# Second scan stage of an eight-image state-space model: one 1024-wide PSUM buffer and a new order of work

## What was changed

The second scan stage gets functions of its own on every engine. Two PSUM banks become one 1024-wide buffer `pp`; the block scale, the projections, the step-size polynomial and the output of an image pass through it in turn. State 3 is now formed by VectorE and state 15 by GpSimd. Each pair of states is one window `w`: TensorE issues in it the spread of a B row, at most one projection, and one sum of a pair, two windows behind its product. The output of an image is projected two bodies later, with its weights in a buffer of its own. The second half of z is projected from the shifted copy of the input, on the other 64 rows. Two loads of the last stage share a semaphore.

```diff
+POOL_1 = (1, 5, 7, 9, 11, 13, 15)
+DVE_1 = tuple(s for s in range(NS) if s not in POOL_1)
...
-            xp = [sb(f"xin{p}", [P, 4 + L], to=st) for p in range(2)]
+            xp = [sb(f"xin{p}", [P, 8 + L], to=st) for p in range(2)]
...
+            wout = [sb(f"wout{p}", [P, C], to=st) for p in range(2)]
...
+        pp = psum[:, 6:8, :]
+        pp_flat = pp.rearrange("p a b -> p (a b)")
...
@@ GpSimd @@
+                def block_in(m):
+                    if not (m.k is None and m.c < 2):
+                        pool.wait_ge(ph.x_mm, 2 * (m.n - 1))
+                    pool.wait_ge(ph.rstd, m.n + 1)
+                    nc.gpsimd.tensor_tensor(xp[m.par][0:C, 4:4 + L], R[:, bass.ds(m.image * L, L)], rstd, ALU.mult).then_inc(ph.xp, 1)
+                def body(q, first, left):
+                    if first:
+                        block_in(q)
+                        block_in(q + 1)
+                        input_term(q, 0)
+                    for k in range(NS // 2):
+                        if k == 0 and not first and left > 0:
+                            block_in(q + 1)
+                        product(q, k)
+                        if k < 6:
+                            input_term(q, k + 1)
+                        if k == 6 and left > 0:
+                            input_term(q + 1, 0)
...
@@ ScalarE @@
+                def square_in(m):
+                    act.wait_ge(ph.post_ev, m.n + 1)
+                    if not (m.k is None and m.c == 0):
+                        act.wait_ge(ph.sc_mm, m.n)
+                    nc.scalar.activation(square, R[:, bass.ds(m.image * L, L)], ACT.Square).then_inc(ph.sq, 1)
+                def scale_out(m):
+                    wait(act, ph.xp, m.n)
+                    act.wait_ge(ph.sc_mm, m.n + 1)
+                    nc.scalar.activation(rstd, pp_flat[0:C, :], ACT.Ln, bias=eps_c[0:C, :]).then_inc(ph.sc_ev, 1)
+                    act.wait_ge(ph.sc_ev, m.n + 1)
+                    nc.scalar.activation(rstd, rstd, ACT.Exp, scale=-0.5).then_inc(ph.rstd, 1)
+                def z_out(m):
+                    act.wait_ge(ph.z_mm, m.n + 1)
+                    wait(act, ph.dtu, m.n)
+                    nc.scalar.activation(raw[:, 1, :], pp_flat, ACT.Copy).then_inc(ph.z_ev, 1)
+                def x_out(m, h):
+                    act.wait_ge(ph.x_mm, 2 * m.n + h + 1)
+                    nc.scalar.activation(raw[:, 0, h * HL:(h + 1) * HL], pp[:, h, :], ACT.Identity,
+                                         bias=wpre[m.par][:, ph.col["conv_b"]:ph.col["conv_b"] + 1]).then_inc(ph.x_ev, 1)
+                def silus(m):
+                    act.preload_act_table_set(SILU)
+                    act.wait_ge(ph.x_ev, 2 * m.n + 2)
+                    wait(act, ph.du, m.n - 1)
+                    nc.scalar.activation(us[m.par][:, 0, :], raw[:, 0, :], ACT.Silu).then_inc(ph.us, 1)
+                    wait(act, ph.yz, m.n - 1)
+                    nc.scalar.activation(us[m.par][:, 1, :], raw[:, 1, :], ACT.Silu).then_inc(ph.us, 1)
+                    act.preload_act_table_set(LN_EXP)
+                def dt_out(m):
+                    bias = wpre[m.par][:, ph.col["dt_b"]:ph.col["dt_b"] + 1]
+                    act.wait_ge(ph.dt_mm, m.n + 1)
+                    act.wait_ge(ph.us, 2 * m.n + 2)
+                    nc.scalar.activation(absx, pp_flat, ACT.Abs, bias=bias)
+                    nc.scalar.activation(relu, pp_flat, ACT.Relu, bias=bias).then_inc(ph.dt_ev, 1)
+                def exp_part(m):
+                    act.wait_ge(ph.dt_ev, m.n + 1)
+                    nc.scalar.activation(expx, absx, ACT.Exp, scale=-1.0).then_inc(ph.ex, 1)
+                def bc_out(m):
+                    act.wait_ge(ph.bc_mm, m.n + 1)
+                    wait(act, ph.bbc, ND * (m.n - 1))
+                    wait(act, ph.saved[m.par], 16 * m.half)
+                    nc.scalar.activation(bcx[m.par], pp_flat[C:P, :], ACT.Copy).then_inc(ph.bc_ev, 1)
+                def square_part(m):
+                    act.wait_ge(ph.ex, m.n + 1)
+                    act.wait_ge(ph.bc_ev, m.n + 1)
+                    nc.scalar.activation(pp_flat, expx, ACT.Square, bias=half_b).then_inc(ph.sqk, 1)
+                def log_part(m):
+                    nc.scalar.activation(logs, expx, ACT.Ln, bias=one_c).then_inc(ph.ln, 1)
+                def dt_copy(m):
+                    act.wait_ge(ph.dtu, m.n + 1)
+                    nc.scalar.activation(dt[m.par][:], pp_flat, ACT.Copy).then_inc(ph.dt, 1)
+                def front(m, w):
+                    if w == 2:
+                        z_out(m)
+                    if w == 3:
+                        x_out(m, 0)
+                    if w == 4:
+                        x_out(m, 1)
+                        silus(m)
+                        dt_out(m)
+                    if w == 5:
+                        exp_part(m)
+                        bc_out(m)
+                        square_part(m)
+                    if w == 6:
+                        log_part(m)
+                def body(q, first, left):
+                    if first:
+                        for m in (q, q + 1):
+                            square_in(m)
+                            scale_out(m)
+                        for w in range(NS // 2):
+                            front(q, w)
+                        dt_copy(q)
+                        decay_sb(q, 0)
+                    for w in range(NS // 2):
+                        if w != 1:
+                            decay_ps(q, 2 * w + 1)
+                        if w < 7:
+                            decay_sb(q, 2 * w + 2)
+                        if w == 0:
+                            decay_sb(q, 3)
+                        if w == 0 and not first and left > 0:
+                            scale_out(q + 1)
+                        if left > 0:
+                            front(q + 1, w)
+                        if w == 1 and left > 1:
+                            square_in(q + 2)
+                    if left > 0:
+                        dt_copy(q + 1)
+                        decay_sb(q + 1, 0)
...
@@ TensorE @@
+                def sum_pair(q, k):
+                    pe.wait_ge(ph.prod, NS // 2 * q.n + k + 1)
+                    for h in range(2):
+                        for j in range(2):
+                            i = nc.tensor.matmul(ypsum[:, h, :], ident[:], prod[RING_OF[q.par][k]][:, j, HALVES[h]],
+                                                 start=False, stop=(k == NS // 2 - 1 and j == 1))
+                    i.then_inc(ph.ysum, 1)
+                def scale(m, fronts):
+                    pe.wait_ge(ph.sq, m.n + 1)
+                    wait(pe, ph.sc_ev, m.n)
+                    wait(pe, ph.dtu, fronts)
+                    wait(pe, ph.dt, fronts)
+                    for h in range(2):
+                        i = nc.tensor.matmul(pp[:, h, :], mean_c[0:C, :], square[:, HALVES[h]], start=True, stop=True)
+                    i.then_inc(ph.sc_mm, 1)
+                def project_z(m, scales, residuals):
+                    w, x = wpre[m.par], xp[m.par]
+                    pe.wait_ge(ph.xp, m.n + 1)
+                    pe.wait_ge((ph.wpre0, ph.wpre1)[m.par], 16 * (m.half + 1))
+                    pe.wait_ge((ph.shift0, ph.shift1)[m.par], 16 * (m.half + 1))
+                    pe.wait_ge(ph.sc_ev, scales)
+                    pe.wait_ge(ph.post_ev, up + residuals)
+                    for h in range(2):
+                        rows_h = HALF[h]
+                        i = nc.tensor.matmul(pp[:, h, :], w[rows_h, W_Z:W_Z + DI], x[rows_h, 4 + h + h * HL:4 + h + (h + 1) * HL],
+                                             start=True, stop=True)
+                    i.then_inc(ph.z_mm, 1)
...
+                def project_out(m, fronts, scales):
+                    pe.wait_ge(ph.yz, m.n + 1)
+                    pe.wait_ge((ph.wout0, ph.wout1)[m.par], 16 * (m.half + 1))
+                    pe.wait_ge(ph.dtu, fronts)
+                    pe.wait_ge(ph.dt, fronts)
+                    pe.wait_ge(ph.sc_ev, scales)
+                    pe.wait_ge(ph.post_ev, up + m.n)
+                    for h in range(2):
+                        i = nc.tensor.matmul(pp[0:C, h, :], wout[m.par][:, :], y1[:, HALVES[h]], start=True, stop=True)
+                    i.then_inc(ph.post_mm, 1)
+                def body(q, first, left):
+                    second = q.k is None and q.c == 1
+                    if first:
+                        scale(q, 0)
+                        scale(q + 1, 0)
+                        project_z(q, 2, 0)
+                        for h in range(2):
+                            project_x(q, h)
+                        project_dt(q)
+                        project_bc(q)
+                        spread_b(q, 0)
+                    for w in range(NS // 2):
+                        if w < 7:
+                            spread_b(q, 2 * w + 2)
+                        elif left > 0:
```

(244 more changed lines are left out.)

69 lines of the change are left out of this document (55 added, 14 removed).

## What the kernel has to compute

```python
def mamba_mixer(x, in_w, cw, cb, xp_w, dt_w, dt_b, A_log, Dp, out_w):
    xz = x @ in_w
    u, z = jnp.split(xz, 2, axis=-1)
    uc = conv1d_causal_depthwise(u, cw)          # 4 taps
    uc = jax.nn.silu(uc + cb)
    x_dbl = uc @ xp_w
    dt_r, Bm, Cm = x_dbl[..., :16], x_dbl[..., 16:32], x_dbl[..., 32:]
    dt = jax.nn.softplus(dt_r @ dt_w + dt_b)
    A = -jnp.exp(A_log)
    # h_t = exp(dt_t A) h_(t-1) + dt_t uc_t B_t ;  y_t = sum over 16 states of h_t C_t
    y = selective_scan(uc, dt, A, Bm, Cm, Dp)    # + uc * Dp
    y = y * jax.nn.silu(z)
    return y @ out_w

for i in range(6):
    residual = hidden if residual is None else hidden + residual
    hidden = mamba_mixer(rmsnorm(residual, norm_w[i]), ...)
```

## Where the time went without the edit

| | us |
|---|---|
| median of 3 runs | 4685.09 (4684.74 to 4687.41) |
| the profiled execution | 4684.63 |
| its span | 4682.8 |
| PE busy (TensorE) | 4121.8 |
| DVE busy (VectorE) | 3772.8 |
| POOL busy (GpSimd) | 3502.6 |
| ACT busy (ScalarE) | 2457.8 |

### One profiled run, no edit

How to read it: one execution, slowest core, us unless ns; L and a number is a source line. 1 busy time by engine, 2 the same in 40 slices (tenths; PEclk the granted TensorE clock), 3 DMA queues, 4 the chain that set the end, 5 groups by cost and what they waited for, 6 DMA issues and landing times. The chain is left out here.

```text
span 4682.8 us, 40849 instructions
## 1 busy us (share of the span) xinstructions
PE 4121.8 (88%) x10016; PEld 1443.2 (31%) x10016; DVE 3772.8 (81%) x2998; ACT 2457.8 (52%) x2772; POOL 3502.6 (75%) x1079
## 2 busy tenths in 40 slices
PE   3899898998699999999999999999999999997888
PEld 1333333332233333333333333333333333332222
DVE  4888888886288888888888888888888888893555
ACT  2444444442455556555555555655555555544665
POOL 2888788885288888888988888888888888980000
PEclk8999999997599999999999999999999999997999
DMA  5555555554255655555555555555555555552222
GB/s 157 202 196 202 204 201 196 194 196 138 75 204 208 217 209 207 209 214 213 207 212 210 207 209 209 204 208 214 209 210 208 208 207 216 209 197 84 91 94 89
DMA packets 184767, 882.86 MB, mean 189 GB/s; under 512 B 24112, under 2 KB 32688, under 8 KB 118672
## 3 DMA queue, kind: packets, MB, share of 16 engines
q1 hardware_dynamic: 184720, 882.31, 52.4%
HBM read 845.87 MB, written 17.50 MB: 184 GB/s over the span
## 5 line engine op out<-in xcount | busy, mean ns | idle before, releaser
L595 POOL TENSOR_TENSOR prod<-hst,c_sb 128x2048 f32<-128x2048 f32 x512 | 2314.7, 4521 | 372.3 <-PE psum L987 238.0
L987 PE MATMUL psum<-prod,ident 128*128 128x512 f32 x4096 | 1985.0, 627 | 3.4 <-POOL prod L595 3.4
L1298 DVE TENSOR_TENSOR_SCAN hst<-dA,psum 128x1024 f32<-128x1024 f32 x576 | 1316.2, 2285 | 72.4 <-DVE psum L1277 49.0
L987 PEld LDWEIGHTS psum<-prod,ident 128*128 128x128 f32 x4096 | 784.3, 199 | 1183.4 <-issue 1103.5
L587 POOL TENSOR_TENSOR dbu<-dtu,dbu 128x1024 f32<-128x1024 f32 x448 | 1056.7, 2359 | 119.3 <-DVE dtu L1329 114.5
L1298 DVE TENSOR_TENSOR_SCAN hst<-psum,dbu 128x1024 f32<-128x1024 f32 x448 | 1019.2, 2275 | 13.6 <-POOL dbu L587 13.3
L1277 DVE TENSOR_TENSOR psum<-dtu,psum 128x1024 f32<-128x1024 f32 x576 | 701.6, 1218 | 230.9 <-PE psum L969 230.9
L1005 PE MATMUL psum<-xin,wpre 128*128 128x512 f32 (+1 forms) x960 | 521.0, 653 | 55.9 <-DMA wpre<-w_m 23.6
L699 ACT ACTIVATE psum<-dt,wpost 128x1024 f32<-128x1024 f32 x336 | 375.3, 1117 | 314.9 <-DVE hst L1298 314.0
L685 ACT ACTIVATE dA<-dt,wpost 128x1024 f32<-128x1024 f32 x432 | 491.2, 1137 | 8.5 <-ACT dt L788 8.4
L969 PE MATMUL psum<-rows,ident 32*128 32x512 f32 x1152 | 345.8, 678 | 149.2 <-DVE hst L1298 149.1
(11 more groups left out here) (159 smaller groups left out, 3341.3 us busy)
## 6 DMA issues: line engine op xcount, KB each, us to landing
c_sb<-bc_scratch SPq DMA_DIRECT2D x512, 1024.0 KB, 4.6
dbu<-bc_scratch SPq DMA_DIRECT2D x448, 512.0 KB, 5.4
gsp<-g_scratch SPq DMA_DIRECT2D x64, 512.0 KB, 3.7
xin<-xin SPq DMA_DIRECT2D x64, 255.8 KB, 5.2
wpre<-w_m SPq DMA_DIRECT2D x48, 322.0 KB, 4.9
wpre<-w_m SPq DMA_DIRECT2D x16, 386.0 KB, 5.0
wpost<-v_m SPq DMA_DIRECT2D x48, 104.0 KB, 4.4
bc_scratch<-rows SPq DMA_DIRECT2D x32, 128.0 KB, 2.5
```

Source lines behind the costliest of these rows:

```text
L595: nc.gpsimd.tensor_tensor(prod[RING_OF[q.par][k]][:], hst[RING_OF[q.par][k]][:], c_sb[k % 2][:], ALU.mult).then_inc(ph.prod, 1)
L987: i = nc.tensor.matmul(ypsum[:, h, :], ident[:], prod[RING_OF[q.par][k]][:, j, h * HL:(h + 1) * HL], start=False, stop=(k == NS // 2 - 1 a ...
L1298: nc.vector.tensor_tensor_scan(hst[RING_OF[q.par][s // 2]][:, s % 2, :], decay, term, 0.0, ALU.mult, ALU.add).then_inc(ph.scan, 1)
```

## Measured

Run time stayed within half a per cent, down by 0.29%.

The changed kernel took 4671.56 us (median; 4669.43 to 4673.31) beside 4684.91 us for the kernel before in the same runs: a ratio of 0.9971, 95% interval 0.9960 to 0.9982. That is 13.4 us less over the 48 images of the stage, 0.28 us per image, where 3 us per image were forecast.

A forecast was written before the change was run, and what follows sets the result against it. No engine alone was taken to bound the kernel before; with GpSimd the fullest queue left, 54.6 us of work plus waits of 1.2, 2 and 0.7 make 58.5 us per image, 48 x 3 = 144 us less: 4540 us, range 4465 to 4650.

The forecast's parts named there:

- the sum: Second scan stage, per image: 54.6 us GpSimd work plus waits of 1.2, 2 and 0.7 make 58.5 us, 3 below now.
- passed on by VectorE: Second scan stage: 2 us per image of VectorE's wait behind ScalarE's window, counted as passed on to GpSimd.
- left over: Second scan stage: an estimated 0.7 us per image that remains of today's 7 us of waits.
- Fewer stalls: The real gain: each state pair gets one short TensorE task beside its sum, and output leaves an image late.
- GpSimd's wait for the new scale: New wait of about 1.2 us on GpSimd, whose block input waits for the new image's scale.
- VectorE's wait behind ScalarE's bunched window: New wait of about 2 us: ScalarE runs activation, table load and both step-size evictions ahead of the next decay.
- The step-size chain: On VectorE, ten 512-wide operations of about 0.68 us become five 1024-wide at about 1.22, 0.7 us less.
- The other side: Rival: single buffer's hand-overs stop in-order queues, costing 1 us more than stalls removed, ending at 4735 us; chance of slower 0.14.

The follow-up runs named there:

- all three re-orderings together: Changed kernel with sum of pair 5 ahead of the boundary spread, skip term ahead of row 6's spread, state 11's decay ahead of the step-size evictions: 4677.55 us.

## Looking back

### Why the prediction was wrong

The forecast was 4540 us: 58.5 us per image for 61.5, as GpSimd's 54.6 us of work plus 3.9 us of waits. Measured were 4671.6 us, 61.4 us per image in the changed kernel's trace. The direction was right, the size was not.

**The main cause is TensorE's clock.** The change took waits and work away, and TensorE gave the time back by running slower: its granted clock fell from 0.97 to 0.94 of full speed, and one slow stretch per image became two. A sum behind 3.6 us of idle time took 5.40 us for 3.70, and the skip term behind 1.3 us of idle time 3.53 for 1.96, 3.3 us lost per image; the kernel before lost 1.7, in the spread (1.48 for 1.13) and the sum (5.00 for 3.70) behind its boundary. What shows that this costs time, and is not merely there: with the skip term issued earlier, which alone left the time at 4672.2 us, six filling matmuls per image (by a weight of zeros, so that no result changes) in TensorE's two gaps at the image boundary raised the clock from 0.94 to 1.00 and brought the kernel to 4600.5 us. That is 72 us, 1.5 per image, for doing more work. It is shown on this re-ordering; the changed kernel's own order was not run with all its gaps filled. With four filling matmuls in one of them it took 4672.9 us, but there too an image at a clock of 0.99 took 59.5 us and its neighbours, at 0.94 and 0.97, over 62. The Trainium skill, page "TensorE: Matmul & The Clock Gate", section "Part 1: The HAM clock gate", says that "the default state is throttled, and activity releases the throttle"; the trace agrees in the re-ordered kernel, with 1.00 where the gaps were filled and 0.94 where they were not. The kernel before goes the other way: four filling matmuls in one of its gaps brought 0.95 for 0.97.

**The step that failed** was the sum, which took GpSimd as the fullest queue and set its waits at 1.2 us of its own, 2 passed on by VectorE and 0.7 left over. It had no term for TensorE's speed. It took the waits between the queues as time that a better order gives back, with TensorE as fast as before; the runs showed TensorE at a lower clock behind gaps of 1.3 and 3.6 us, for 3.3 us lost per image in the changed kernel.

- "Fewer stalls": half right. The gating's wait for sums, 1.7 us per image, and the polynomial's 1.45 for ScalarE went. GpSimd's wait for sums fell from 3.7 to 1.7. VectorE's input terms wait as long as before, and the residual now waits 28.6 us in 1000, 1.8 per image, which was not foreseen: the late output stands behind the scale and the slow sum.
- GpSimd's wait for the new scale, forecast at 1.2 us, measured 0.9 (15.0 us in 1000, some 16.3 images). VectorE's wait behind ScalarE's bunched window, for the decay of state 11, forecast at 2 us, measured 1.3 (21.7 in 1000). But with that decay computed ahead of the step-size evictions the kernel took 4670.2 us: its wait went and others took its place.
- GpSimd's other waits were set too low. What VectorE passed on to GpSimd, forecast at the same 2 us, measured 3.3, as its wait for the step size, and it stayed 3.3 with that decay computed first. The 0.7 us "left over" measured 2.5, for TensorE's sums and VectorE's scans. In all 6.7 us where 3.9 were forecast; with six filling matmuls and the full clock they are 5.4, in an image of 59.9. There VectorE, with 54.2 us of work, waits 5.7 us: about 1.4 each for rows, residual and decay, and 1.2 for its own instruction before (20.4 in 1000). GpSimd's longest wait is for VectorE, so VectorE's queue may have been the one to count from; no run shows this.
- The step-size chain, forecast to save 0.7 us per image: right. Five operations of 1.21 us replace ten of 0.68; VectorE as a whole is 0.4 us per image less busy.
- The other side, a single buffer whose hand-overs cost more than they save, did not come about: the kernel became 13 us faster, and in the re-ordering with six filling matmuls, at the full clock, the same buffer takes 59.9 us per image.

Of the 131 us that are missing (144 forecast, 13 come), 72 are the clock, as far as fillers on the re-ordered kernel can show it; the rest, as a remainder, are the waits that the sum set too low. What the change would be worth if the kernel before also ran at the full clock stays open: with four filling matmuls at its boundary the slow stretch moved into the next sum (6.43 us for 3.70), the clock was lower, and it took 4828.6 us.

### What to carry to other kernels

Before counting a TensorE gap as slack, look at how long the same matmul takes ahead of it and behind it: if it takes half as long again behind the gap, a change that moves the gap moves that cost too. When re-orderings move waits but leave the time where it was, read the granted clock of each image, not its mean over the stage: here the image at 0.99 took 59.5 us beside neighbours at 62.5. Cheap matmuls that change no result, put into the gaps, are a test of this and can be a remedy. Here most of the gain came only when both gaps of the boundary were closed: with the skip term issued earlier, filling the first brought 21 us and filling the second as well a further 51. They can also cost: four of them in one gap of the kernel before made it 142 us slower.

### What was not expected of the hardware

- Most images took 61.4 us, to 0.1 us, in the kernel before, in the re-ordering with the early skip term and in all three re-orderings together, with different waits in each. Why it settles at one value was not isolated.
- Gaps of 1.3 us (skip term 3.53 us) and 1.5 us (output projection 3.63 for 1.9) were followed by a slow stretch as well as those of 3.4 to 3.6 us. With four filling matmuls in the gap ahead of it, the 1.5 us gap was followed by a slow stretch in some images and by none in others (output projection 1.93 us).
- Issuing a sum ahead of the boundary at which it ran slowly, with no work added, made the kernel slower: 4716.2 us at a clock of 0.91.
